# Zero rows in small matmuls, fold products a step later and four result buffers in a two-layer graph kernel

## The chip, the core and the metric

One core of a Trainium2 chip runs the whole program. The metric is the device time of one execution in microseconds; the time before is the median of 3 runs. The profile is of one further execution, with every instruction's start and length.

## What is computed

Two graph-attention layers over 10000 nodes with 512 features and 20000 edges (5000 pairs and one loop per node), then a router that sends tokens to 8 experts. Cut to what matters:

```python
def gat_conv(x, src, dst, W, att_src, att_dst, bias):
    h = (x @ W).reshape(N, HEADS, HID)             # 4 heads of 256
    a_src = jnp.sum(h * att_src, axis=-1)
    a_dst = jnp.sum(h * att_dst, axis=-1)
    e = leaky_relu(a_src[src] + a_dst[dst], 0.2)
    m = segment_max(e, dst); e = exp(e - m[dst])
    alpha = e / (segment_sum(e, dst)[dst] + 1e-16)
    return segment_sum(alpha[:, :, None] * h[src], dst).reshape(N, HEADS * HID) + bias

h = relu(gat_conv(layernorm(x), src, dst, W1, att_src1, att_dst1, b1))
h = relu(gat_conv(h, src, dst, W2, att_src2, att_dst2, b2))
x = x + h @ fcW + fcb
x = x + moe(layernorm(x), gate_w, experts)         # sinkhorn, top 1250 of each expert
```

## The kernel before

Nodes are worked in 79 tiles of 128. The work has four stages, and all five engines meet at a barrier (the semaphore `phase`) between them. Each engine has its own instruction stream, written out by hand step by step; an engine runs its stream in order, and semaphores tie the streams together. Products are done in a high and a low part of each operand, so each block of a product is three matmuls.

Stage 1 computes x @ W1 for one tile per step i: TensorE transposes tile i + 1 (L1175), then does 36 product matmuls for tile i (L1226 to L1228); VectorE normalises, ScalarE and VectorE split the transposed tile in its two parts (`high`, `low`) and copy products out (`left`, `right`), SyncE stores them. Into this stage other work is woven: counts of edges, the attention columns of W2 (VectorE, `late_columns`, steps 46 to 69), and the folding of fcW with the gate: `FOLD_STEP` is 70, and in step 70 + c, c = 0 to 7, TensorE transposes block c of fcW (`fold_turn`, L1195), ScalarE copies it to `prod` (`fold_copy`, L1007, behind `left`, `high` and `deviation` of the same step), and `products` of the same step begins with `fold(c)`, 4 matmuls of 8 columns that the profile shows as 8 (L1208), which waits for that copy. `fold(8)` does the same for fcb. GpSimd loads and splits the last weight pieces (W2, fcW), each behind a count of `fold_turn`.

Stages 2 and 3 are the two layers (`gat_layer(0)`, `gat_layer(1)`). Step i of a layer has on TensorE: the product of tile i with W2 (layer 1: 72 matmuls, L1263 to L1265) or fcW (layer 2: two parts of 24 with 264 and 256 columns, L1277 to L1279, each begun by a bias matmul of 64 rows, L1274); the transposes of tile i + 1 (`turn`, L1290); the sums over edges of tile i + 2 (`sums`, L1303 to L1305); and `own_sums`, three matmuls of 8 columns with 128, 32 and 1 rows (L1323 to L1325). VectorE adds the gathered rows (`gather`, L1868), makes low parts (`low_messages`, `low`) and in layer 2 `residual` (L1906, adds x and writes `result`), `spread_of` (variance) and `scale_of`. ScalarE then writes the normalised row beside it (`normalised`), and SyncE stores both halves to `out` and `xn_rows`. `result` has two buffers, so `residual(t, 0)` waits for the store of tile t - 2. For every batch of tiles (8 in the steady part) four steps carry extra work on VectorE (`pack_terms`, `shift_terms`, `find_shares`, `keep_shares`). GpSimd fetches attention rows and neighbour rows by indirect DMA and does one power per tile.

Stage 4 is the router and the experts; the change does not touch it.

Of the kernel before, what the change touches and what calls it, by code (L numbers as in the profile page):

```python
# [6 lines left out]
F32R = mybir.dt.float32r  # L7
BF16 = mybir.dt.bfloat16
I32 = mybir.dt.int32
# [4 lines left out]
P = 128  # L14
# [90 lines left out]
def gnn_ffn_kernel(nc, x, src, dst, W1, att_src1, att_dst1, b1, W2, att_src2, att_dst2, b2, fcW, fcb,  # L105
                   gate_w, experts, out):
    ctx = ExitStack()
    with ctx:
# [197 lines left out]
        msgq = sbg("msgq", [P, 2 * HID], F32R)  # L306
        one_rows = sbg("one_rows", [2 * C1, P], F32R)
        one_zero = sbg("one_zero", [1, 2, HEADS], F32R)
        own = sbg("own", [P, 2, H])
# [24 lines left out]

        fcb_in = gathered[0:2 * C1, 0:D + EXPERTS]
        fcb_rows = sbg("fcb_rows", [2 * C1, D + EXPERTS], F32R)
        row_int = sbg("row_int", [2 * C1, 1], I32)
        row_mask = sbg("row_mask", [2 * C1, 1])
        x_plus = sbg("x_plus", [P, 2, D])
# [29 lines left out]
        copied = sem("copied")  # L369
        stored = [sem("stored0"), sem("stored1")]  # L370
        bias_in = sem("bias_in")
        x_again_got = [sem("x_again_got0"), sem("x_again_got1")]
# [155 lines left out]
        def by_node(n, t):  # L528

            return bank((1, (2 * t + 1) % 3)[n])[:, 512 - 2 * HEADS:512]  # L530

        def folded(c):

            return bank(3 * (c % 2))[:, FOLDED + c // 2 * EXPERTS:FOLDED + (c // 2 + 1) * EXPERTS]

# [54 lines left out]
        def _(sp):  # L590
# [73 lines left out]
            def gat_layer(n):  # L664
# [16 lines left out]
                def store(t):  # L681
                    if not 0 <= t < NT:
                        return
                    if n == 0:
                        sp.wait_ge(copied, 3 * (t + 1))
                        sp.dma_start(h_rows[1][t * P:(t + 1) * P, :], result[:, t % 2, :]).then_inc(stored[t % 2], 16)
                    else:
                        sp.wait_ge(xn2_ready, t + 1)
                        rows = P if t < NT - 1 else LAST
                        sp.dma_start(out[t * P:t * P + rows, :], result[0:rows, t % 2, 0:D]).then_inc(stored[t % 2], 16)  # L690
                        sp.dma_start(xn_rows[t * P:t * P + rows, :], result[0:rows, t % 2, D:2 * D]).then_inc(stored[t % 2], 16)

# [31 lines left out]
                if n == 0:  # L724
                    sp.dma_start(fcb_in[:, 0:D], fcb.rearrange("(o n) -> o n", o=1).to_broadcast((2 * C1, D))).then_inc(small_in, 16)
                    for m in range(2):
                        sp.dma_start(bias_row[:, m, :], (b1, b2)[m].rearrange("(o n) -> o n", o=1).to_broadcast((P, H))).then_inc(bias_in, 16)
                for t in range(2):
                    own_rows(t)
                for i in range(-2, NT + 2):  # L730
# [7 lines left out]
                    for part, (when, _, last) in enumerate(ATT_STORES[1]):  # L738
                        if n == 0 and when == i:
                            att_store(1, part)  # L740
                for m in range(2):
                    sp.wait_ge(stored[m], 16 * (1 + 2 * n) * ((NT + 1 - m) // 2))
                if n == 1:
# [221 lines left out]
        def _(act):  # L965
# [52 lines left out]
            def gat_layer(n):  # L1018
# [33 lines left out]
                def normalised(t):  # L1052
                    if not 0 <= t < NT or n == 0:
                        return
                    act.wait_ge(scale_ready, t + 1)
                    act.activation(result[:, t % 2, D:2 * D], result[:, t % 2, 0:D], ACT.Identity, bias=ln_scale[:, t, 1:2], scale=ln_scale[:, t, 0:1]).then_inc(xn2_ready, 1)

# [81 lines left out]
        def _(pe):  # L1139
# [70 lines left out]
            def products(t):  # L1210
# [3 lines left out]
                if not t.early(2):  # L1214
                    pe.wait_ge(h1_left, t.n - 1)
                    pe.wait_ge(h1_right, t.n - 1)
                fold(t.n - FOLD_STEP)
                if t.early(1):
# [29 lines left out]
            def gat_layer(n):  # L1248
# [59 lines left out]
                def own_sums(t):  # L1308

                    if not 0 <= t < NT:  # L1310
                        return
                    g, b = nth_tile(n, t), batch_of(t)
                    s, j = nth_batch(n, b) % 2, t - BATCHES[b][0]
                    pe.wait_ge(alpha_ready, nth_batch(n, b) + 1)
                    if n == 0:
                        if g >= 1:
                            pe.wait_ge(own_read, g)
                        if t >= 2:
                            pe.wait_ge(copied, 3 * (t - 2) + 2)
                    elif t >= 3:  # L1320
                        pe.wait_ge(copied, 3 * NT + 2 * (t - 2))
                    shares = by_node(n, t)
                    pe.matmul(shares, hot[:, g % 2, :], beta_t[:, s, 0, j, :, :].rearrange("p v h -> p (v h)"), start=True, stop=False)  # L1323
                    pe.matmul(shares, hot_q[0:C1, g % 2, 0, :], beta_t[0:C1, s, 1, j, :, :].rearrange("p v h -> p (v h)"), start=False, stop=False)
                    pe.matmul(shares, one_rows[0:1, :], one_zero[:].rearrange("p v h -> p (v h)"), start=False, stop=True).then_inc(own_summed, 1)  # L1325

# [168 lines left out]
        def _(dve):  # L1495
# [213 lines left out]
            dve.wait_ge(small_in, 16)  # L1709
            dve.tensor_copy(fcb_in[:, D:D + EXPERTS], folded(KH)[0:2 * C1, :])  # L1710
            for k in range(KH):
# [4 lines left out]
            dve.wait_ge(consts, 2)  # L1716
            dve.tensor_scalar(row_int[:], part_no[0:2 * C1, :], C1 - 1, None, ALU.bitwise_and)
            dve.drain()
            dve.tensor_copy(one_rows[:], ones[0:2 * C1, :])
            dve.tensor_scalar(row_mask[:], row_int[:], 0.0, None, ALU.is_equal)  # L1720
            dve.drain()
            dve.tensor_scalar(one_zero[:, 0, :], ones[0:1, 0:HEADS], 1.0, None, ALU.mult)
            dve.tensor_scalar(one_zero[:, 1, :], ones[0:1, 0:HEADS], 0.0, None, ALU.mult)
            dve.tensor_scalar(fcb_rows[:], fcb_in, row_mask[:, 0:1], None, ALU.mult)
# [6 lines left out]
            def gat_layer(n):  # L1731
# [163 lines left out]
                def residual(t, part):  # L1895
# [12 lines left out]
                def variance(s, ready):  # L1908
                    dve.drain()
                    dve.bn_stats(ln2[:, 0:6], result[:, s, 0:D])  # L1910
                    dve.drain()
# [13 lines left out]
                def spread_of(t):  # L1925
                    if not 0 <= t < NT or n == 0:
                        return
                    variance(t % 2, var_ready)

# [6 lines left out]
                def overfull_tile(t, rows, count, before_it, nth):  # L1936
# [69 lines left out]
                    else:  # L2006
                        dve.wait_ge(m_x_got, 32 * own_nth + 16)
                        for part in range(2):
# [3 lines left out]
                                          gate_base[:, bass.ds(t, 1), :].rearrange("p o a -> p (o a)"), ALU.add).then_inc(m_gated, 1)  # L2012
                        variance(0, m_var)
                        dve.wait_ge(m_pow, own_nth + 1)
# [270 lines left out]
```

## Time and profile before

| | |
|---|---|
| median of 3 runs | 3267.12 us (3266.76 to 3273.33) |
| the profiled execution | 3272.16 us, its span 3270.4 us |
| TensorE busy | 2843.6 us, 87% of the span |
| VectorE busy | 2244.3 us, 69% |
| GpSimd busy | 1471.5 us, 45% |
| ScalarE busy | 1121.1 us, 34% |

Busy shares are means over stages with different limits, so they do not say what bounds a stage. The stage of a stretch is read from the lines that run in it; what a step waits for is read from the idle time in front of an instruction and from what ended it. The granted clock is the share of full speed that TensorE was allowed: 1.00 is 2.4 GHz, 0.5 is 1.2 GHz, and other values are means of the two.

### The profile page before, as it was taken

The numbers are of one execution on the slowest core, as the hardware profiler recorded it, in microseconds if no ns is written. First come the engines' busy times: TensorE is split into PE (matmuls) and PEld (weight loads), VectorE is DVE, ScalarE is ACT, GpSimd is POOL, SyncE is SP. The second block draws the span as 40 slices with busy tenths as digits, with TensorE's granted clock in tenths as the row PEclk, the third lists the DMA queues.
The fourth block names the chain that finished last, engine by engine and source line by source line (L and its number), as shares of the span: only waits on it lengthen the run. The fifth ranks groups of instructions, "written<-read, shape, count | busy, mean of one in ns | idle before, by whom it ended". The sixth has DMA issues, their size and how long they took to land.

```text
span 3270.4 us, 52412 instructions
## 1 busy us (share of the span) xinstructions
PE 2843.6 (87%) x18192; PEld 2639.0 (81%) x18193; DVE 2244.3 (69%) x5795; ACT 1121.1 (34%) x2044; POOL 1471.5 (45%) x1473
## 2 busy tenths in 40 slices
PE   8999997489999999999999468999999997117998
PEld 8999997379999999999999357888888886116776
DVE  6887782367766666666665468888878886787663
ACT  2222221133333333333332135555555553202233
POOL 6760121474443444344210665666666622005776
PEclk9999997689999999999999779999999998558999
DMA  3343552234344344434342234555555554105787
GB/s 114 121 130 126 149 154 71 68 98 115 99 122 118 103 119 118 103 115 114 115 107 84 80 106 150 164 185 175 170 164 175 163 181 150 51 0 107 136 143 131
DMA packets 219761, 400.17 MB, mean 122 GB/s; under 512 B 95782, under 2 KB 96054, under 8 KB 219488
## 3 DMA queue, kind: packets, MB, share of 16 engines
q1 hardware_dynamic: 139088, 261.43, 25.3%
q0 software_dynamic: 80400, 135.28, 18.6%
q8 instruction: 149, 2.44, 0.3%
q14 instruction: 124, 1.02, 0.1%
HBM read 290.20 MB, written 145.82 MB: 133 GB/s over the span
## 4 chain that ended last, share of the span: by engine, by line
PE 53%; DVE 17%; issue 8%; DMA 7%; POOL 6%; DVEq 6%; ACT 2%; SPq 1%; POOLq 1%; ACTq 0%
PE ps L1263 10%; PE ps L1265 9%; PE ps L1264 9%; DMA xn_rows<-result 5%; PE ps L1226 3%; PE ps L1228 3%; PE ps L1227 3%; PE ps L1290 3%; DVE act_lo L1880 2%; DVEq L1849 2%; POOL dst_att L834 2%; POOL src_att L834 2%; PE ps L1304 1%; PE ps L1305 1%; PE ps L1303 1%
## 5 line engine op out<-in xcount | busy, mean ns | idle before, releaser
L1263 PE MATMUL ps<-w_hi,act_hi 128*128 128x344 f32 x1896 | 621.9, 328 | 0.0
L1265 PE MATMUL ps<-w_hi,act_lo 128*128 128x344 f32 x1896 | 606.5, 320 | 0.0
L1264 PE MATMUL ps<-w_lo,act_hi 128*128 128x344 f32 x1896 | 605.5, 319 | 0.0
L834 POOL DMA_INDIRECT near_h<-h_rows,src_ok x158 | 160.3, 1014 | 599.3 <-DVEq L1849 562.2
L1277 PE MATMUL ps<-fc_hi,act_hi 128*128 128x256 f32 (+1 forms) x1264 | 387.4, 306 | 0.0
L834 POOL DMA_INDIRECT dst_att<-att_rows,dst_ok x316 | 344.8, 1091 | 88.7 <-issue 88.7
L834 POOL DMA_INDIRECT src_att<-att_rows,src_ok x316 | 307.1, 972 | 167.8 <-issue 95.6
L1045 ACT ACTIVATE act_hi<-ps 128x1024 fp32r<-128x1024 f32 x158 | 161.5, 1022 | 615.4 <-PE ps L1290 615.4
L1278 PE MATMUL ps<-fc_lo,act_hi 128*128 128x256 f32 (+1 forms) x1264 | 368.6, 292 | 0.0
L1279 PE MATMUL ps<-fc_hi,act_lo 128*128 128x256 f32 (+1 forms) x1264 | 368.5, 292 | 0.0
L1263 PEld LDWEIGHTS ps<-w_hi,act_hi 128*128 128x128 f32 x1896 | 357.3, 188 | 2.8
L1265 PEld LDWEIGHTS ps<-w_hi,act_lo 128*128 128x128 f32 x1896 | 357.0, 188 | 0.0
L1264 PEld LDWEIGHTS ps<-w_lo,act_hi 128*128 128x128 f32 x1896 | 356.8, 188 | 0.0
L1226 PE MATMUL ps<-w_hi,xT_hi 128*128 128x344 f32 (+1 forms) x948 | 319.0, 336 | 0.8 <-DVEq L1544 0.8
L1227 PE MATMUL ps<-w_lo,xT_hi 128*128 128x344 f32 (+1 forms) x948 | 312.1, 329 | 0.0
L1228 PE MATMUL ps<-w_hi,xT_lo 128*128 128x344 f32 (+1 forms) x948 | 311.9, 329 | 0.0
L1028 ACT ACTIVATE near_h<-near_h,alpha_t 128x256 f32<-128x256 f32 x632 | 268.0, 496 | 76.8 <-DVEq L1828 42.6
L1868 DVE SCALAR_TENSOR_TENSOR gathered<-own,own_share,ps 128x256 f32<-128x256 f32 x632 | 261.6, 476 | 31.6 <-PE ps L1305 16.9
L1880 DVE SCALAR_TENSOR_TENSOR act_lo<-ps,act_hi 128x1024 fp32r<-128x1024 f32 x158 | 193.5, 1225 | 120.9 <-ACT act_hi L1045 111.3
L1277 PEld LDWEIGHTS ps<-fc_hi,act_hi 128*128 128x128 f32 x1264 | 251.0, 199 | 21.9 <-issue 3.0
L1278 PEld LDWEIGHTS ps<-fc_lo,act_hi 128*128 128x128 f32 x1264 | 251.5, 199 | 0.0
L1279 PEld LDWEIGHTS ps<-fc_hi,act_lo 128*128 128x128 f32 x1264 | 250.2, 198 | 0.0
(386 smaller groups left out, 6235.6 us busy)
## 6 DMA issues: line engine op xcount, KB each, us to landing
own<-h_rows SPq DMA_DIRECT2D x158, 512.0 KB
h_rows<-h_out SPq DMA_DIRECT2D x79, 512.0 KB, 2.9
h_rows<-result SPq DMA_DIRECT2D x79, 512.0 KB
x_in<-in_x_dram SPq DMA_DIRECT2D x78, 256.0 KB
x_plus<-in_x_dram SPq DMA_DIRECT2D x78, 256.0 KB
out_dram<-result SPq DMA_DIRECT2D x78, 256.0 KB
xn_rows<-result SPq DMA_DIRECT2D x78, 256.0 KB
ew_raw<-in_L_ffn_experts_dram SPq DMA_DIRECT2D x8, 1024.0 KB, 13.2
```

The costliest lines, as they stand in the source:

```text
L834: pool.indirect_dma_start(out=to, out_offset=None, in_=rows_of, in_offset=bass.IndirectOffsetOnAxis(ap=index, axis=0), bounds_check=end, o ...
L1028: act.activation(near_h[:, g % 2, c], near_h[:, g % 2, c], ACT.Copy, scale=alpha_t[:, s, j * HEADS + m:j * HEADS + m + 1])
L1226: pe.matmul(cols, xT_hi[:, t.s, a], w1_hi[:, k, w], start=(k == 0), stop=False)
L1227: pe.matmul(cols, xT_hi[:, t.s, a], w1_lo[:, k, w], start=False, stop=False)
L1228: mm = pe.matmul(cols, xT_lo[:, t.s, a], w1_hi[:, k, w], start=False, stop=(k == KD - 1))
L1263: pe.matmul(cols, act_hi[:, g % 2, a], w2_hi[:, k, w], start=(k == 0), stop=False)
L1264: pe.matmul(cols, act_hi[:, g % 2, a], w2_lo[:, k, w], start=False, stop=False)
L1265: mm = pe.matmul(cols, act_lo[:, g % 2, a], w2_hi[:, k, w], start=False, stop=(k == KH - 1))
L1277: pe.matmul(cols, act_hi[:, g % 2, a], fc_hi[:, k, w], start=False, stop=False)
L1278: pe.matmul(cols, act_hi[:, g % 2, a], fc_lo[:, k, w], start=False, stop=False)
L1279: mm = pe.matmul(cols, act_lo[:, g % 2, a], fc_hi[:, k, w], start=False, stop=(k == KH - 1))
L1868: dve.scalar_tensor_tensor(gathered[:, c], own[:, g % 2, c], own_share[:, m:m + 1], head_sums(m), ALU.mult, ALU.add)
```

## The change

Fold: `fold(c)` for c = 0 to 7 is issued by `products` of step 71 + c, a step behind its transpose and copy; `fold(8)` joins the last step, and the PSUM bank of each folded block moves with it. Rows: the bias operands `one_rows` and `fcb_rows` and the own-share operands grow from 64, 32 and 1 rows to 128, with zeros in the rows that were not there; VectorE sets these up once between stages 1 and 2, and the fcb transfer writes 128 partitions. Buffers: in layer 2 `result_of(t)` takes turns over `result` and `bias_row` (not needed any more there), which makes four buffers, with four store semaphores.

```diff
-        one_rows = sbg("one_rows", [2 * C1, P], F32R)
-        one_zero = sbg("one_zero", [1, 2, HEADS], F32R)
+        one_rows = sbg("one_rows", [P, P], F32R)
+        one_zero = sbg("one_zero", [P, 2, HEADS], F32R)
...
-        fcb_in = gathered[0:2 * C1, 0:D + EXPERTS]
-        fcb_rows = sbg("fcb_rows", [2 * C1, D + EXPERTS], F32R)
+        fcb_in = gathered[:, 0:D + EXPERTS]
+        fcb_rows = sbg("fcb_rows", [P, D + EXPERTS], F32R)
...
+        first_row = sbg("first_row", [P, 1])
...
+        def result_of(t):
+
+            return (result, bias_row)[t // 2 % 2][:, t % 2, :]
+
         def folded(c):
 
-            return bank(3 * (c % 2))[:, FOLDED + c // 2 * EXPERTS:FOLDED + (c // 2 + 1) * EXPERTS]
+            return bank(3 * ((c + 1) % 2) if c < KH else 0)[:, FOLDED + c // 2 * EXPERTS:FOLDED + (c // 2 + 1) * EXPERTS]
...
-                        sp.dma_start(out[t * P:t * P + rows, :], result[0:rows, t % 2, 0:D]).then_inc(stored[t % 2], 16)
-                        sp.dma_start(xn_rows[t * P:t * P + rows, :], result[0:rows, t % 2, D:2 * D]).then_inc(stored[t % 2], 16)
+                        sp.dma_start(out[t * P:t * P + rows, :], result_of(t)[0:rows, 0:D]).then_inc(out_stored[t % 4], 16)
+                        sp.dma_start(xn_rows[t * P:t * P + rows, :], result_of(t)[0:rows, D:2 * D]).then_inc(out_stored[t % 4], 16)
...
-                    sp.dma_start(fcb_in[:, 0:D], fcb.rearrange("(o n) -> o n", o=1).to_broadcast((2 * C1, D))).then_inc(small_in, 16)
+                    sp.dma_start(fcb_in[:, 0:D], fcb.rearrange("(o n) -> o n", o=1).to_broadcast((P, D))).then_inc(small_in, 16)
...
-                for m in range(2):
-                    sp.wait_ge(stored[m], 16 * (1 + 2 * n) * ((NT + 1 - m) // 2))
+                if n == 0:
+                    for m in range(2):
+                        sp.wait_ge(stored[m], 16 * ((NT + 1 - m) // 2))
+                else:
+                    for m in range(4):
+                        sp.wait_ge(out_stored[m], 32 * ((NT + 3 - m) // 4))
...
-                fold(t.n - FOLD_STEP)
+                fold(t.n - FOLD_STEP - 1)
+                if t.n == NT - 1:
+                    fold(KH)
...
-                    pe.matmul(shares, hot_q[0:C1, g % 2, 0, :], beta_t[0:C1, s, 1, j, :, :].rearrange("p v h -> p (v h)"), start=False, stop=False)
-                    pe.matmul(shares, one_rows[0:1, :], one_zero[:].rearrange("p v h -> p (v h)"), start=False, stop=True).then_inc(own_summed, 1)
+                    pe.matmul(shares, hot_q[:, g % 2, 0, :], beta_t[:, s, 1, j, :, :].rearrange("p v h -> p (v h)"), start=False, stop=False)
+                    pe.matmul(shares, one_rows[:], one_zero[:].rearrange("p v h -> p (v h)"), start=False, stop=True).then_inc(own_summed, 1)
...
+            dve.tensor_scalar(first_row[:], part_no[:], 0.0, None, ALU.is_equal)
...
+            dve.memset(row_mask[2 * C1:P, :], 0.0)
+            dve.tensor_scalar(one_zero[:, 0, :], ones[:, 0:HEADS], first_row[:, 0:1], None, ALU.mult)
+            dve.tensor_scalar(one_zero[:, 1, :], ones[:, 0:HEADS], 0.0, None, ALU.mult)
+            dve.tensor_scalar(beta_t[:].rearrange("p s c j v h -> p (s c j v h)"), iota[:, 0:1].to_broadcast((P, 4 * BATCH_MOST * 2 * HEADS)), 0.0, None, ALU.mult)
+            dve.drain()
...
-                        if t >= 2:
-                            dve.wait_ge(stored[t % 2], 16 * ((NT + 1 - t % 2) // 2) + 32 * (t // 2))
+                        if t >= 4:
+                            dve.wait_ge(out_stored[t % 4], 32 * (t // 4))
...
-                    dve.tensor_tensor(result[:, t % 2, c], bank(q % 3)[:, 0:D // 2], x_plus[:, t % 2, c], ALU.add).then_inc(copied, 1)
+                    dve.tensor_tensor(result_of(t)[:, c], bank(q % 3)[:, 0:D // 2], x_plus[:, t % 2, c], ALU.add).then_inc(copied, 1)
```

## Rows read from the trace of the kernel before

**Rows 1.** Stretches: bounds; busy us of TensorE, weight loads, VectorE, ScalarE, GpSimd; clock; DMA.

```profile
1985.00:2745.00 760.00, 703.80 (x4776) 630.15 (x4776) 619.37 (x1681) 402.75 (x700) 423.20 (x433) 0.96 0.55 169
702.00:1800.00 1098.00, 1098.00 (x6931) 1056.82 (x6930) 712.15 (x1532) 381.55 (x685) 405.40 (x409) 1.00 0.40 110
...
499.00:603.00 104.00, 86.84 (x446) 85.01 (x446) 21.75 (x80) 14.74 (x35) 8.25 (x6) 0.78 0.18 59
```

**Rows 2.** TensorE in time order, stage 1: start, length, operation, idle before and releaser.

```profile
443.88 0.40 PE L1226 MATMUL ps<-w_hi,xT_hi 128*128 128x344 f32 x1
...
449.69 0.60 PE L1175 MATMUL ps<-ident,x_norm 128*128 128x128 f32 x4
...
548.25 0.60 PE L1175 MATMUL ps<-ident,x_norm 128*128 128x128 f32 x4
548.69 0.60 PE L1195 MATMUL ps<-ident,stage 128*128 128x128 f32 x4
552.28 1.84 PE L1208 MATMUL ps<-gate_c,prod 128*128 128x8 f32 x8 [3.00 <-ACT prod L1007]
...
588.05 1.03 PE L1208 MATMUL ps<-gate_c,prod 128*128 128x8 f32 x8 [1.09 <-ACT prod L1007]
588.93 0.41 PE L1226 MATMUL ps<-w_hi,xT_hi 128*128 128x344 f32 x1
589.18 0.32 PE L1227 MATMUL ps<-w_lo,xT_hi 128*128 128x344 f32 x1
```

**Rows 3.** Waits of the whole span: who for whom, total us, times, longest.

```profile
PE ps L1208 <- ACT prod L1007: 26.2, 8, 9.1
```

**Rows 4.** TensorE, ScalarE and VectorE in time order, stage 1's last ten steps.

```profile
487.92 0.60 PE L1195 MATMUL ps<-ident,stage 128*128 128x128 f32 x4
...
496.85 0.58 ACT L1007 ACTIVATE prod<-ps 128x512 f32<-128x512 f32 x1
...
603.09 0.51 DVE L1620 COPY h_out<-ps 128x336 f32<-128x336 f32 x1 [5.96 <-PE ps L1228]
```

**Rows 5.** VectorE in time order, behind the set-up between stages 1 and 2.

```profile
621.71 0.18 DVE L1751 TENSOR_TENSOR edge_terms<-src_att,dst_att 128x16 f32<-128x16 f32 x1 [6.71 <-DMA dst_att<-att_rows,dst_ok]
```

**Rows 6.** TensorE in time order, one step of layer 1.

```profile
1209.67 0.27 PE L1324 MATMUL ps<-beta_t,hot_q 32*128 32x8 f32 x1
1209.80 0.25 PE L1325 MATMUL ps<-one_zero,one_rows 1*128 1x8 f32 x1
1209.98 0.42 PE L1263 MATMUL ps<-w_hi,act_hi 128*128 128x344 f32 x1
1210.24 0.32 PE L1264 MATMUL ps<-w_lo,act_hi 128*128 128x344 f32 x1
```

**Rows 7.** TensorE in time order, one step of layer 2.

```profile
2266.16 0.39 PE L1304 MATMUL ps<-msg_lo,hot 128*128 128x512 f32 x1
2266.39 0.39 PE L1305 MATMUL ps<-msgq,hot_q 128*128 128x512 f32 x1
2266.71 0.38 PE L1274 MATMUL ps<-fcb_rows,one_rows 64*128 64x256 f32 x1
2267.02 0.39 PE L1277 MATMUL ps<-fc_hi,act_hi 128*128 128x256 f32 x1
2267.25 0.28 PE L1278 MATMUL ps<-fc_lo,act_hi 128*128 128x256 f32 x1
2267.37 0.28 PE L1279 MATMUL ps<-fc_hi,act_lo 128*128 128x256 f32 x1
```

**Rows 8.** Waits of VectorE from 1985 to 2745 us.

```profile
DVE result L1906 <- DMA xn_rows<-result: 46.8, 41, 3.9
DVE gathered L1868 <- PE ps L1305: 15.9, 22, 1.5
...
DVE att L1905 <- PE ps L1279: 5.7, 6, 1.1
```

**Rows 9.** Waits of GpSimd from 1985 to 2745 us.

```profile
POOL ln L865 <- DVE ln L1914: 197.8, 66, 8.8
```

More of the change, by code:

```diff
@@ L333, in gnn_ffn_kernel @@
         m_msg = result[:, 1, :]
-        fcb_in = gathered[0:2 * C1, 0:D + EXPERTS]
-        fcb_rows = sbg("fcb_rows", [2 * C1, D + EXPERTS], F32R)
-        row_int = sbg("row_int", [2 * C1, 1], I32)
-        row_mask = sbg("row_mask", [2 * C1, 1])
+        fcb_in = gathered[:, 0:D + EXPERTS]
+        fcb_rows = sbg("fcb_rows", [P, D + EXPERTS], F32R)
+        row_int = sbg("row_int", [P, 1], I32)
+        row_mask = sbg("row_mask", [P, 1])
+        first_row = sbg("first_row", [P, 1])
         x_plus = sbg("x_plus", [P, 2, D])
@@ L370, in gnn_ffn_kernel @@
         stored = [sem("stored0"), sem("stored1")]
+        out_stored = [sem(f"out_stored{n}") for n in range(4)]
         bias_in = sem("bias_in")
@@ L1055, in normalised @@
                     act.wait_ge(scale_ready, t + 1)
-                    act.activation(result[:, t % 2, D:2 * D], result[:, t % 2, 0:D], ACT.Identity, bias=ln_scale[:, t, 1:2], scale=ln_scale[:, t, 0:1]).then_inc(xn2_ready, 1)
+                    act.activation(result_of(t)[:, D:2 * D], result_of(t)[:, 0:D], ACT.Identity, bias=ln_scale[:, t, 1:2], scale=ln_scale[:, t, 0:1]).then_inc(xn2_ready, 1)
                 def overfull_tile(t, rows, count, before_it, nth):
@@ L1709, in _ @@
             dve.wait_ge(small_in, 16)
-            dve.tensor_copy(fcb_in[:, D:D + EXPERTS], folded(KH)[0:2 * C1, :])
+            dve.tensor_copy(fcb_in[:, D:D + EXPERTS], folded(KH))
             for k in range(KH):
@@ L1716, in _ @@
             dve.wait_ge(consts, 2)
-            dve.tensor_scalar(row_int[:], part_no[0:2 * C1, :], C1 - 1, None, ALU.bitwise_and)
+            dve.tensor_scalar(row_int[:], part_no[:], C1 - 1, None, ALU.bitwise_and)
+            dve.tensor_scalar(first_row[:], part_no[:], 0.0, None, ALU.is_equal)
             dve.drain()
-            dve.tensor_copy(one_rows[:], ones[0:2 * C1, :])
+            dve.tensor_copy(one_rows[:], ones[:])
             dve.tensor_scalar(row_mask[:], row_int[:], 0.0, None, ALU.is_equal)
             dve.drain()
-            dve.tensor_scalar(one_zero[:, 0, :], ones[0:1, 0:HEADS], 1.0, None, ALU.mult)
-            dve.tensor_scalar(one_zero[:, 1, :], ones[0:1, 0:HEADS], 0.0, None, ALU.mult)
+            dve.memset(row_mask[2 * C1:P, :], 0.0)
[3 more added lines that the diff above has]
+            dve.drain()
             dve.tensor_scalar(fcb_rows[:], fcb_in, row_mask[:, 0:1], None, ALU.mult)
@@ L1901, in residual, with variance @@
                         dve.wait_ge(x_again_got[t % 2], 16 * (t // 2 + 1))
-                        if t >= 2:
-                            dve.wait_ge(stored[t % 2], 16 * ((NT + 1 - t % 2) // 2) + 32 * (t // 2))
+                        if t >= 4:
+                            dve.wait_ge(out_stored[t % 4], 32 * (t // 4))
                     if part == 1:
                         dve.tensor_tensor(gates[:, t, :], bank(q % 3)[:, D // 2:D // 2 + EXPERTS], gate_base[:, t, :], ALU.add)
-                    dve.tensor_tensor(result[:, t % 2, c], bank(q % 3)[:, 0:D // 2], x_plus[:, t % 2, c], ALU.add).then_inc(copied, 1)
-                def variance(s, ready):
+                    dve.tensor_tensor(result_of(t)[:, c], bank(q % 3)[:, 0:D // 2], x_plus[:, t % 2, c], ALU.add).then_inc(copied, 1)
+                def variance(rows, ready):
                     dve.drain()
-                    dve.bn_stats(ln2[:, 0:6], result[:, s, 0:D])
+                    dve.bn_stats(ln2[:, 0:6], rows)
                     dve.drain()
@@ L1927, in spread_of @@
                         return
-                    variance(t % 2, var_ready)
+                    variance(result_of(t)[:, 0:D], var_ready)
                 def scale_of(t):
@@ L2012, in overfull_tile @@
                                           gate_base[:, bass.ds(t, 1), :].rearrange("p o a -> p (o a)"), ALU.add).then_inc(m_gated, 1)
-                        variance(0, m_var)
+                        variance(result[:, 0, 0:D], m_var)
                         dve.wait_ge(m_pow, own_nth + 1)
```

## The prediction, made before the changed kernel ran

> **What bounds the kernel now.** I read the chain of waits first, then busy time and granted clock by stretch, then the waits of each engine inside a stretch, last the instruction rows of single steps. The chain is mostly TensorE's product lines, and one transfer stands out in it: the store of xn_rows. Three stretches matter [rows 1]. From 499 to 603 us (the end of the x @ W1 stage) TensorE's clock averages 0.78 of full speed. From 702 to 1800 us (layer 1) TensorE is busy all the time at full clock, VectorE for 712 of 1098 us. From 1985 to 2745 us (layer 2) TensorE is busy 704 of 760 us and VectorE 619. So there are three separate sums, one for each part of the change.
>
> **1. Fold products a step later.** Before, `products(t)` begins with `fold(t - 70)`, which needs ScalarE's copy of the block that TensorE transposed just ahead of it in the same step. ScalarE takes that copy only behind `deviation`, which waits for VectorE's statistics; the reader sees TensorE stand 3.00 us ahead of L1208 [rows 2]. This occurs 8 times, 26.2 us in all, the longest 9.1 us [rows 3]. The mean clock of 0.78 says that stops cost more than their idle time: part of the stretch runs at 1.2 GHz instead of 2.4 GHz.
>
> A step later, block c is asked for when its copy is most of a step old. From the first block transpose, begun at 487.92 and done at 488.4 [rows 4], TensorE then has this work, priced by rows without a stop [rows 2]: 9 x 36 products, one step's being 449.69 - 443.88 = 5.81, so 52.3; 7 transposes at 548.69 - 548.25 = 0.44, so 3.1; 7 block transposes of the same four matmuls, 3.1; 9 folds of 8 short matmuls at 588.93 - 588.05 = 0.88, so 7.9. Sum 66.4. One wait remains at the head, because VectorE, and ScalarE behind it, are still late from the attention columns: `fold_turn(1)` needs the copy that ends at 497.43 [rows 4], while TensorE would be there at 488.4 + 5.8 + 0.4 = 494.6. That is 2.8 us. With 69.2 us the last product ends at 557.6; before, VectorE picks it up at 603.09 [rows 4]. **Gain 45 us.** A fold starts 552.28 - 548.25 = 4.0 us into its step now, and a step will last 0.44 + 0.44 + 0.88 + 5.81 = 7.6 us, so the copy stays covered; without that cover each step would get its 3.00 us back. SyncE's stores and loads run per tile and follow the tiles; GpSimd waits for block transposes before it stages the last two fcW pieces, and these come earlier. If the wait at the head drops the clock for one or two stretches, that costs some 3 to 8 us; if VectorE turns up sooner, I gain 2. So 37 to 47.
>
> All engines wait for the end of this stage, so the gain passes on whole. Behind it VectorE's set-up grows by a compare, a memset, a wide multiply by zero and a drain, and the fcb transfer doubles. Both are costed at nothing: VectorE then stands 6.71 us for the attention rows that GpSimd fetches [rows 5]. Without that cover it would be 1 to 2 us, once.
>
> **2. All rows in the own-share matmuls (layer 1).** From L1324 to the second product matmul the starts are 0.13, 0.18 and 0.26 us apart, together 0.57 [rows 6]. Short 128-row matmuls start 0.88 / 8 = 0.11 apart [rows 2], a product 5.81 / 36 = 0.16 after the one before. The trace has no short 128-row matmul of this type behind another, so I bound it. With 0.11 twice and 0.25 for the first product (what is seen behind a fold [rows 2], which is of another type) it is 0.47; with 0.10 twice and 0.16 it is 0.36. The gain is 0.10 to 0.21 per tile; I take the middle, 0.15, as neither row is nearer. Layer 1 waits for TensorE alone, so 79 tiles give **12 us** (8 to 17).
>
> Speaking for it, in the Trainium skill, TensorEngine Tiling (Array Packing), Key Properties: a change of the tiling mode drains TensorE. By that rule the gaps vanish whole, which is the upper end.
>
> **3. Bias rows and four result buffers (layer 2).** First TensorE. Around the 64-row bias matmul the starts are 0.32, 0.31 and 0.23 apart; between full-row ones they are 0.23 (512 columns) and 0.12 (256) [rows 7]. So each bias matmul costs 0.09 + 0.19 + 0.11 = 0.39 beyond its work, two a tile make 0.77. The own shares add little here, as one of the two follows them. For the 70 tiles of the stretch TensorE has 54 us less: 704 - 54 = 650.
>
> Then VectorE. `residual(t, 0)` waits until the store of tile t - 2 has landed, and that store starts only behind `scale_of`, ScalarE's `normalised` and SyncE's issue. Of the 760 us VectorE stands 46.8 for this store and 15.9 + 5.7 = 21.6 for TensorE [rows 8]. The rest, 692 us, is its own instructions and their spacing. That is above TensorE's 650, so VectorE sets the end after the change, and 692 is the floor. With four buffers `residual` asks for the store of tile t - 4, two steps older than one whose wait was at most 3.9 us, while a tile takes some 10. So the 46.8 go. Of the 21.6 I take a third off: TensorE arrives earlier, but in tiles without batch work the two engines will run almost in step. Sum 54 us; the floor gives 68. The lower end is a store wait of which half turns into waits for GpSimd or ScalarE, 25. GpSimd stands 197.8 us of the stretch waiting for VectorE [rows 9], so on average it has room. The ends of the layer, outside the stretch, hold a few more store waits: 3 us. Layer 2: **57 us** (28 to 71).
>
> No new wait is added. SyncE waits at the end of the layer for four counts instead of two, on the same last stores; routing is untouched.
>
> **Sum.** 45 + 12 + 57 = 114 us. The profiled execution took 3272.16 us, 5.0 above the median of the runs (3267.12). Against it the sum gives 3158, against the median 3153, which I predict. The low ends together (73) give 3194, the high ends (135) 3132.
>
> **Rivals.**
> *Rows are free.* The gaps may come from short streams and not from the change of row count: then part 2 and the bias give nothing, TensorE keeps its 704 us, and the buffers alone bring layer 2 from 760 to about 730, as 704 of TensorE and 692 of VectorE leave little to take. 45 + 30 + 3 = 78, time 3189. For it: the product behind a fold also is late, 0.25 instead of 0.16, at full rows [rows 2]. Against it: 0.31 us behind a bias matmul whose own columns take 0.12 [rows 7]. The Trainium skill, TensorE: Matmul & The Clock Gate, LDWEIGHTS, says that a weight load takes the same time with 32 rows as with 128, by which zeros in more rows would neither cost nor save.
>
> *The wait changes its name.* In layer 2 the engines are close, and VectorE gets only 25 us. 45 + 12 + 28 = 85, time 3182. For it: after the change TensorE (650) and VectorE (692) are within 6%, and each needs the other in every tile. Against it: ScalarE is busy 403 of 760 us [rows 1], and GpSimd waits for VectorE, not the other way round [rows 9].
>
> *The clock stays low in the folds.* Only the 26.2 us of idle go. 26 + 12 + 57 = 95, time 3172. Against it: hardly any idle is left to lower it.
>
> *Slower.* One mechanism: with less work TensorE idles in the long batch steps of layer 2 and is granted 1.2 GHz there for so long that it becomes the bound. Its 650 us stand at a mean clock of 0.96 [rows 1], that is 624 at full speed. It gives everything back when layer 2's stretch reaches 760 + 60 = 820, a mean clock of 0.76; at 0.74 the stretch takes 843 and the kernel 3290. Against it: idle would be 56 of 706 us, 8%, and it is 56 of 760, 7%, now.
>
> *It does not do what it says* would need the folds to wait still; their semaphore count is that of a copy one step old, so it has no share of its own beyond the clock case.
>
> **How the numbers follow.** Forecast 0.65 (own range 3135 to 3175), wait renamed 0.18, rows free 0.07, low clock in the folds 0.05, slower 0.05. The range 3132 to 3194 takes in the bounds of the three parts and the next three cases, and leaves out the slower one and the tails. 0.2% (6.5 us) is about what a measurement of this kernel can tell from no change. All cases but the last are faster by more than that: faster 0.95; the last splits into slower 0.04 and same 0.01.
>
> **What would show it.** Part 1: no wait of L1208 for the copy but the first, a mean clock above 0.95 where the folds run, the last product near 558 us. Part 2: L1324 to the second product in 0.36 to 0.47 us, and layer 1 shorter by 8 to 17 us. Part 3: no wait of `residual` for xn_rows, 0.12 us behind the bias matmul, VectorE's waits under 20 us where they are 68 now. The prediction is wrong if the folds' steps stay near 13 us, or if VectorE's store wait comes back at about the same length for GpSimd's power, ScalarE's messages or TensorE.

## The result, and the profile after

The changed kernel takes 3150.81 us (median of 4 runs, 3144.99 to 3153.27); the kernel before, run beside it, 3266.94 us (4 runs). The ratio is 0.9643 [0.9617, 0.9669], a gain of 116 us. Its profiled execution took 3153.27 us with a span of 3151.5 us.

Where the time went is read stage by stage from the two traces. The last copy of the x @ W1 stage starts at 603.09 us before and at 558.58 after; layer 1 is taken from its first `act_lo` to the first of layer 2, layer 2 from its first `act_lo` to its last, that of tile 79.

| stretch | before | after | gain | foretold |
|---|---|---|---|---|
| x @ W1, to its last copy | 603.1 | 558.6 | 44.5 | 45 |
| layer 1 | 1134.0 | 1118.5 | 15.5 | 12 |
| layer 2 | 953.7 | 898.7 | 55.0 | 57 |
| router and experts, untouched | 523.4 | 520.1 | 3.3 | 0 |

The untouched last row is a warning on precision: it lay between 514 and 525 us in all the profiles of this study, so a single execution carries some 5 us that have nothing to do with the change. Layer 1 is sharper: it took 1132.0 to 1135.7 us in the four profiles of this study without the full rows, and 1118.1 to 1120.6 in the seven with all of them. Layer 2 is not: with the same code for it, experiments 1 and 5 took 948.2 and 942.7 us where this profile of the kernel before has 953.7. The changed kernel took 898.7 in both of its profiles, so layer 2's gain is 44 to 55 us, and the table has the upper end.

Stretches of the changed kernel (bounds; busy us of TensorE, weight loads, VectorE, ScalarE, GpSimd; clock; DMA), which answer to [rows 1]; the first holds one tile's products less than its counterpart there (1099 matmuls of L1289 against 1116 of L1277):

```profile
1930.00:2627.00 697.00, 639.65 (x4717) 608.12 (x4716) 614.11 (x1663) 396.90 (x691) 427.10 (x429) 0.96 0.58 182
658.00:1735.00 1077.00, 1077.00 (x6891) 1044.47 (x6890) 710.77 (x1527) 380.31 (x681) 408.73 (x409) 1.00 0.41 112
499.00:558.00 59.00, 59.00 (x398) 58.88 (x397) 21.46 (x79) 13.46 (x32) 7.53 (x5) 0.97 0.33 104
```

In the last line TensorE is busy all of the 59 us and its mean clock is 0.97, where it was busy 86.84 of 104 us at 0.78. In the first, TensorE has 639.65 us for some 69 tiles, which is 649 for 70; 650 was foretold. Layer 1 is full of TensorE work as before, only shorter.

TensorE in time order (start, length, operation, idle before and releaser), which answers to [rows 2]; L1218 is the fold, L1205 the block transpose:

```profile
495.67 0.63 PE L1185 MATMUL ps<-ident,x_norm 128*128 128x128 f32 x4 [1.70 <-DVE xT_lo L1623]
497.34 0.63 PE L1205 MATMUL ps<-ident,stage 128*128 128x128 f32 x4 [1.04 <-ACT prod L1017]
497.80 0.96 PE L1218 MATMUL ps<-gate_c,prod 128*128 128x8 f32 x8
...
501.45 0.49 PE L1239 MATMUL ps<-w_lo,xT_hi 128*128 128x344 f32 x1
501.73 0.49 PE L1240 MATMUL ps<-w_hi,xT_lo 128*128 128x344 f32 x1
...
502.91 0.32 PE L1240 MATMUL ps<-w_hi,xT_lo 128*128 128x344 f32 x1
503.07 0.32 PE L1238 MATMUL ps<-w_hi,xT_hi 128*128 128x344 f32 x1
...
505.95 0.60 PE L1185 MATMUL ps<-ident,x_norm 128*128 128x128 f32 x4
506.38 0.60 PE L1205 MATMUL ps<-ident,stage 128*128 128x128 f32 x4
506.82 0.96 PE L1218 MATMUL ps<-gate_c,prod 128*128 128x8 f32 x8
...
513.44 0.60 PE L1185 MATMUL ps<-ident,x_norm 128*128 128x128 f32 x4
```

The fold follows the transpose without a stop, and a step takes 513.44 - 505.95 = 7.49 us (7.6 foretold). The two waits at 495.67 and 497.34, together 2.74 us, are what is left at the head (2.8 foretold); 1.70 of it falls ahead of the tile's own transpose and not of the block's. This stop does lower the clock for a while: behind it the products start some 0.29 us apart, and from 502.29 on 0.16.

VectorE in time order, from the end of the stage to layer 1, which answers to [rows 4] and [rows 5]:

```profile
558.58 0.51 DVE L1632 COPY h_out<-ps 128x336 f32<-128x336 f32 x1 [6.84 <-PE ps L1240]
...
569.32 0.29 DVE L1738 TENSOR_SCALAR beta_t<-iota 128x256 fp32r<-128x256 f32 x1
...
576.81 0.17 DVE L1767 TENSOR_TENSOR edge_terms<-src_att,dst_att 128x16 f32<-128x16 f32 x1 [5.50 <-DMA dst_att<-att_rows,dst_ok]
```

The new set-up work is there (the wide multiply by zero took 0.29 us), and VectorE still waits 5.50 us behind it for the attention rows (6.71 before). It was costed at nothing, and none of it reached the end: the wait only got 1.2 us shorter.

TensorE, one step of layer 1, which answers to [rows 6], and one of layer 2, which answers to [rows 7]:

```profile
1200.43 0.17 PE L1335 MATMUL ps<-beta_t,hot 128*128 128x8 f32 x1
1200.45 0.25 PE L1336 MATMUL ps<-beta_t,hot_q 128*128 128x8 f32 x1
1200.57 0.25 PE L1337 MATMUL ps<-one_zero,one_rows 128*128 128x8 f32 x1
1200.68 0.40 PE L1275 MATMUL ps<-w_hi,act_hi 128*128 128x344 f32 x1
1200.92 0.32 PE L1276 MATMUL ps<-w_lo,act_hi 128*128 128x344 f32 x1
...
2189.35 0.39 PE L1317 MATMUL ps<-msgq,hot_q 128*128 128x512 f32 x1
2189.58 0.28 PE L1286 MATMUL ps<-fcb_rows,one_rows 128*128 128x256 f32 x1
2189.70 0.28 PE L1289 MATMUL ps<-fc_hi,act_hi 128*128 128x256 f32 x1
2189.82 0.28 PE L1290 MATMUL ps<-fc_lo,act_hi 128*128 128x256 f32 x1
```

From L1336 to the second product (L1276) it is 0.47 us, as the slow end of the bound had it. Around the bias matmul the starts are 0.23, 0.12 and 0.12 apart, where they were 0.32, 0.31 and 0.23: the 0.39 us extra are gone whole.

Waits in the stretch 1930 to 2627 us (engine, line, waited for: total us, times, longest), which answer to [rows 8] and [rows 9]:

```profile
DVE msg_lo L1861 <- ACT msg_hi L1045: 5.2, 9, 0.7
DVE gathered L1884 <- PE ps L1317: 4.5, 8, 1.1
DVE att L1921 <- PE ps L1291: 0.7, 2, 0.4
...
POOL ln L875 <- DVE ln L1930: 144.6, 46, 8.0
```

The store wait of `residual` is gone from the list, VectorE waits 5.2 us for TensorE in the two rows that had 21.6 before, and 5.2 us for ScalarE are new. GpSimd still waits 144.6 us for VectorE, so it has room.

### The profile page after: what moved, and what is told of

Read it like the earlier page. It is cut to its first block, busy times and chain, and to the rows that moved or that the text cites. A ratio compares the mean times of both kernels' runs of the same rounds, so it can differ in the third digit from the quotient of the medians.

```text
span 3151.5 us, 52415 instructions
## 1 busy us (share of the span) xinstructions
PE 2741.9 (87%) x18191; PEld 2595.5 (82%) x18193; DVE 2241.9 (71%) x5798; ACT 1119.6 (36%) x2044; POOL 1478.6 (47%) x1473
## 4 chain that ended last, share of the span: by engine, by line
PE 55%; DVE 19%; issue 7%; POOL 7%; DVEq 6%; DMA 3%; ACT 2%; POOLq 1%; ACTq 0%; SPq 0%
PE ps L1275 10%; PE ps L1277 9%; PE ps L1276 9%; PE ps L1238 3%; PE ps L1240 3%; PE ps L1239 3%; PE ps L1302 3%; DVE act_lo L1896 2%; DVE gathered L1884 2%; POOL src_att L844 2%; POOL dst_att L844 2%; POOL out_dram L966 2%; DVE msg_lo L1861 1%; DVEq L1865 1%; PE ps L1316 1%
## 5 line engine op out<-in xcount | busy, mean ns | idle before, releaser
L1275 PE MATMUL ps<-w_hi,act_hi 128*128 128x344 f32 x1896 | 620.3, 327 | 0.0
L1277 PE MATMUL ps<-w_hi,act_lo 128*128 128x344 f32 x1896 | 606.0, 320 | 0.0
L1276 PE MATMUL ps<-w_lo,act_hi 128*128 128x344 f32 x1896 | 605.5, 319 | 0.0
L1289 PE MATMUL ps<-fc_hi,act_hi 128*128 128x256 f32 (+1 forms) x1264 | 368.7, 292 | 0.0
L1275 PEld LDWEIGHTS ps<-w_hi,act_hi 128*128 128x128 f32 x1896 | 357.8, 189 | 1.5
L1276 PEld LDWEIGHTS ps<-w_lo,act_hi 128*128 128x128 f32 x1896 | 357.1, 188 | 0.0
L1277 PEld LDWEIGHTS ps<-w_hi,act_lo 128*128 128x128 f32 x1896 | 357.0, 188 | 0.0
L1238 PE MATMUL ps<-w_hi,xT_hi 128*128 128x344 f32 (+1 forms) x948 | 311.5, 329 | 0.8 <-DVEq L1556 0.8
L1289 PEld LDWEIGHTS ps<-fc_hi,act_hi 128*128 128x128 f32 x1264 | 251.5, 199 | 3.2
```

The lines of the kernel that those rows point to most:

```text
L1238: pe.matmul(cols, xT_hi[:, t.s, a], w1_hi[:, k, w], start=(k == 0), stop=False)
L1275: pe.matmul(cols, act_hi[:, g % 2, a], w2_hi[:, k, w], start=(k == 0), stop=False)
L1276: pe.matmul(cols, act_hi[:, g % 2, a], w2_lo[:, k, w], start=False, stop=False)
L1277: mm = pe.matmul(cols, act_lo[:, g % 2, a], w2_hi[:, k, w], start=False, stop=(k == KH - 1))
L1289: pe.matmul(cols, act_hi[:, g % 2, a], fc_hi[:, k, w], start=False, stop=False)
```

## The experiments

The theory (T): the three parts are three separate gains; the fold's part is idle time and low clock together; the rows' part is the change of row count among matmuls; in layer 2 the store wait and TensorE's bias extra must both go, and VectorE is the floor. Its rivals are those of the prediction, above all that the rows are free, that a wait only changes its name, and that something else than the wait was worth the layer's gain. Each time stands beside runs of the kernel before on the same chip.

**1. The fold alone**, in the kernel before:

```diff
...
-                fold(t.n - FOLD_STEP)
+                fold(t.n - FOLD_STEP - 1)
+                if t.n == NT - 1:
+                    fold(KH)
```

> The kernel before with the fold products a step later and nothing else. My account of part 1: the eight stops of TensorE in front of the folds go but the first, and with them the half-speed clock, so the kernel is 45 us (1.4%) shorter, 37 to 47, all of it ahead of the first barrier; layers 1 and 2 last as long as before. Rival, that the copy is late anyway (the stop moves to the next block transpose): under 15 us. Rival, that only idle time goes and the clock stays low: 26 us.

3217.2 against 3259.97 us, ratio 0.9877 [0.9857, 0.9898]. That is 43 us. In the trace the stage ends at 558.2 us, 44.9 earlier, and both layers are within 6 us of before (1135.7 and 948.2). The windows row of the folds' stretch:

```profile
499.00:558.00 59.00, 59.00 (x399) 58.76 (x397) 19.94 (x75) 13.45 (x32) 7.52 (x5) 0.98 0.31 104
```

Part 1 is worth its 45 us of the stage alone. That the folds stay at a low clock is refuted by 0.98.

**2. The full rows alone**, in the kernel before:

```diff
-                    pe.matmul(shares, hot_q[0:C1, g % 2, 0, :], beta_t[0:C1, s, 1, j, :, :].rearrange("p v h -> p (v h)"), start=False, stop=False)
-                    pe.matmul(shares, one_rows[0:1, :], one_zero[:].rearrange("p v h -> p (v h)"), start=False, stop=True).then_inc(own_summed, 1)
+                    pe.matmul(shares, hot_q[:, g % 2, 0, :], beta_t[:, s, 1, j, :, :].rearrange("p v h -> p (v h)"), start=False, stop=False)
+                    pe.matmul(shares, one_rows[:], one_zero[:].rearrange("p v h -> p (v h)"), start=False, stop=True).then_inc(own_summed, 1)
...
-        fcb_rows = sbg("fcb_rows", [2 * C1, D + EXPERTS], F32R)
+        fcb_rows = sbg("fcb_rows", [P, D + EXPERTS], F32R)
...
```

> The kernel before with 128 rows in the bias and own-share matmuls and nothing else. My account: layer 1 waits for TensorE alone, so it gains what the changed kernel gained there, some 15 us (14.08 to 13.89 us a tile); in layer 2 the loop through the store of two tiles ago sets the pace, not TensorE, so there at most 10 us more: 15 to 25 us in all. Rival, that TensorE's rows set layer 2's pace and the buffers do nothing: 15 + 54, some 70 us. Rival, that rows are free: 0.

3240.43 against 3259.97 us, ratio 0.9934 [0.9921, 0.9948]. Layer 1 takes 1120.6 us (13.4 less), so "rows are free" is refuted. Layer 2 takes 942.1, 11.6 less than in the profile of the kernel before, but hardly less than the 942.7 of experiment 5, whose layer 2 is that of the kernel before: a gain of the rows alone in layer 2 is not shown by the traces. By the times, 19.5 us in all less 13.4 in layer 1 leave some 6.

**3. The four buffers alone**, in the kernel before:

```diff
...
+        def result_of(t):
+
+            return (result, bias_row)[t // 2 % 2][:, t % 2, :]
+
...
-                        if t >= 2:
-                            dve.wait_ge(stored[t % 2], 16 * ((NT + 1 - t % 2) // 2) + 32 * (t // 2))
+                        if t >= 4:
+                            dve.wait_ge(out_stored[t % 4], 32 * (t // 4))
...
```

> The kernel before with four result buffers in layer 2 and nothing else. My account: VectorE's 47 us of waiting for stores go, but TensorE's 704 us in the stretch are then the next bound, above VectorE's 692, so 25 to 40 us; together with fold alone and rows alone that is less than the whole change, as rows pay in layer 2 only once the buffers are there. Rival, that the store was no bound (TensorE was): under 8 us. Rival, that VectorE alone is the bound once the store is gone: 55 us or more.

3240.74 against 3259.97 us, ratio 0.9941 [0.9928, 0.9955]. 19.2 us is less than the 25 to 40 expected. Layer 2 takes 932.6 us, 10 to 21 less than its 942.7 to 953.7 without the buffers. VectorE's waits in the layer's steady part, first with full rows alone (experiment 2, 1985 to 2730 us), then with four buffers alone (this one, 1985 to 2720 us):

```profile
DVE result L1911 <- DMA xn_rows<-result: 47.8, 47, 3.7
...
DVE gathered L1873 <- PE ps L1306: 4.5, 5, 1.1
DVE att L1910 <- PE ps L1280: 2.9, 4, 1.6
```

```profile
DVE gathered L1877 <- PE ps L1314: 30.8, 43, 1.6
...
DVE att L1914 <- PE ps L1288: 6.6, 7, 1.1
...
DVE result L1915 <- PE ps L1288: 3.8, 23, 0.2
DVE bias_row L1915 <- PE ps L1288: 2.6, 14, 0.3
```

With the rows alone TensorE comes in time (7.4 us of waits for it) but the store wait stays at 47.8. With the buffers alone the store wait is gone and waits for TensorE are 43.8 us. In the kernel before they were 23.0, the two rows of [rows 8] and this one:

```profile
DVE result L1906 <- PE ps L1279: 1.4, 9, 0.2
```

So some 21 of the store's 46.8 us changed their name there, as the rival had it. Neither part gets at the gain alone: by their times the fold, the rows and the buffers give 42.8, 19.5 and 19.2 us, 82 in all, and the whole change 116. The 35 us between them come only when rows and buffers are there together: fold and rows without the longer wait give 61 (experiment 4), which is no more than their sum.

**4. Everything changed, but the wait for tile t - 2 kept**, in the changed kernel, which tells the wait from all else that the four buffers bring:

```diff
-                        if t >= 4:
-                            dve.wait_ge(out_stored[t % 4], 32 * (t // 4))
+                        if t >= 2:
+                            dve.wait_ge(out_stored[(t - 2) % 4], 32 * ((t - 2) // 4 + 1))
```

> The changed kernel, with its four buffers, but residual still waits for the store of tile t - 2, as with two. My account: the wait itself is the cost, so layer 2 goes back to its old length or nearly, and what is left is fold and rows in layer 1: 60 to 70 us under the kernel before, 45 to 55 over the changed kernel. Rival, that other buffers help by something else than the wait (addresses, traffic): as fast as the changed kernel.

3198.91 against 3259.97 us, ratio 0.9809 [0.9795, 0.9824]. Layer 2 takes 945.2 us. VectorE's waits, 1930 to 2670 us:

```profile
DVE result L1922 <- DMA xn_rows<-bias_row: 23.6, 20, 3.4
DVE bias_row L1922 <- DMA xn_rows<-result: 20.9, 24, 1.8
```

44.5 us of waiting and 945.2 - 898.7 = 46.5 us of layer 2 come back together. The wait is the cost; that new addresses and semaphores bring anything does not show.

**5. The fold's wait filled with work that nobody uses**, in the kernel before: if the low clock has a price of its own, this wins it back while the wait stays.

```diff
...
+FILL = 28
...
+                if 0 <= t.n - FOLD_STEP < KH:
+                    for _ in range(FILL):
+                        pe.matmul(bank(3 * t.s + 2)[:, 360:488], zero_b[:, 0:P], zero_b[:, 0:P], start=True, stop=True)
```

> The kernel before with 28 matmuls of 128 columns on a constant zero tile, into unused PSUM columns, put in front of each of the eight folds that wait for ScalarE's copy. The wait stays; TensorE only works through most of it. It parts idle time from clock. My account: of the 45 us that the later fold gives, 26 are idle and the rest, some 18, is the half-speed clock behind each stop; with the wait filled the clock stays up, so this kernel is 12 to 18 us shorter than before although it does more work. Rival, that the clock in this stretch falls for another reason or costs nothing: no gain, or a loss of a few us.

3247.47 against 3264.47 us, ratio 0.995 [0.9936, 0.9964]. The stage ends at 585.1 us, 18.0 earlier. The windows row of the folds' stretch, then TensorE in time order, one step:

```profile
499.00:585.00 86.00, 79.30 (x639) 78.01 (x637) 21.73 (x79) 14.74 (x35) 8.29 (x6) 0.97 0.22 72
```

```profile
550.34 1.73 PE L1220 MATMUL ps<-zero_b 128*128 128x128 bf16 x28
553.41 1.06 PE L1209 MATMUL ps<-gate_c,prod 128*128 128x8 f32 x8 [1.34 <-ACT prod L1008]
```

The fold is as late behind its block transpose as before: from the last transposing matmul to the fold's start it is 28.6 us over the eight steps, 28.4 in the kernel before. But with 28 matmuls on zeros in this time the mean clock is 0.97 instead of 0.78, a step in the middle takes 10.65 us instead of 13.66, and the stage is 18 us shorter. So the 45 us are about 26 of waiting [rows 3] and 18 of the 1.2 GHz that the stops brought on: 44 together.

**6. VectorE made lighter in layer 2**, in the changed kernel, by 0.82 us a tile. The output then lacks a correction. It tells whether VectorE alone is the floor.

```diff
-                    dve.tensor_tensor(msgq[low_part, :], near_q[low_part, g % 2, :], msgq[low_part, :].bitcast(F32), ALU.subtract)
+                    if n == 0:
+                        dve.tensor_tensor(msgq[low_part, :], near_q[low_part, g % 2, :], msgq[low_part, :].bitcast(F32), ALU.subtract)
```

> The changed kernel, leaving out in layer 2 the low part of msgq on VectorE (0.82 us a tile with its spacing), so the output lacks that correction. It asks who sets the pace now. If VectorE sets it in every tile: 0.82 x 79, some 65 us less. My account after the two traces: tiles without batch work run at 8.59 us, which is TensorE's own time, and only the three or four tiles of eight with batch work wait for VectorE, so 25 to 40 us less. Rival, that GpSimd or ScalarE sets the pace: under 10 us.

3129.57 against 3264.47 us, ratio 0.9586 [0.957, 0.9602]; experiment 8, on the same chip and with the changed kernel's work, took 3153.8. That is 24 us, just under the 25 to 40 expected, of 65 (79 x 0.82) that VectorE was spared; layer 2 takes 877.9 us, 20.8 less. VectorE's waits, 1930 to 2606 us:

```profile
DVE gathered L1885 <- PE ps L1317: 36.1, 41, 1.2
...
DVE att L1922 <- PE ps L1291: 12.2, 9, 1.7
DVE act_lo L1897 <- ACT act_hi L1055: 10.7, 54, 0.5
```

Its waits for TensorE are 48.3 us, 5.2 in the changed kernel. The tiles tell where. Of every 8, four have little batch work around them and still take 8.59 us from one `act_lo` to the next, 8.60 to 8.67 in the changed kernel, and TensorE holds them: its matmuls start there without a gap. The three tiles with the most batch work got 0.7 to 1.0 us shorter, and the one behind them 0.7 longer (medians of 10.57 and 11.27), as TensorE has to catch up. VectorE's lead as a bound was smaller than what was taken away.

**7. The bias matmuls of layer 2 left out**, in the changed kernel, so that the output lacks fcb; the same question from TensorE's side:

```diff
-                    pe.matmul(cols, one_rows[:], fcb_rows[:, w], start=True, stop=False)
...
-                        pe.matmul(cols, act_hi[:, g % 2, a], fc_hi[:, k, w], start=False, stop=False)
+                        pe.matmul(cols, act_hi[:, g % 2, a], fc_hi[:, k, w], start=(k == 0), stop=False)
```

> The changed kernel without the two bias matmuls per tile in layer 2, so the output lacks fcb (0.12 us each, 19 us of TensorE's time in 79 tiles). If TensorE alone held the tiles without batch work: 0.25 x some 45 tiles, 11 us less. My account: TensorE at 8.59 us and VectorE at 8.66 us a tile are level there, so taking it from TensorE alone gives under 5 us.

3159.98 against 3264.47 us, ratio 0.9683 [0.9668, 0.9698]: no gain at all over experiment 8 (3153.8). The windows row of the stretch, to be read against the same stretch of the changed kernel above:

```profile
1930.00:2627.00 697.00, 629.86 (x4563) 595.98 (x4562) 611.15 (x1654) 396.02 (x690) 426.38 (x429) 0.95 0.58 182
```

TensorE is busy 9.8 us less in the same 697 us, its waits for VectorE at the transposes (L1301) grow from 57.4 to 66.5 us, and layer 2 takes 900.5 us instead of 898.7. Here VectorE is the floor. Why the time is even 6 us above that of experiment 8 stays open; the traces' layers do not show it.

**8. The wait for tile t - 3**, in the changed kernel:

```diff
-                        if t >= 4:
-                            dve.wait_ge(out_stored[t % 4], 32 * (t // 4))
+                        if t >= 3:
+                            dve.wait_ge(out_stored[(t - 3) % 4], 32 * ((t - 3) // 4 + 1))
```

> The changed kernel with four buffers, where residual waits for the store of tile t - 3. My account: the store misses its time by 1 to 4 us with two buffers, and a tile takes 8.6 us or more, so one tile more is enough and the fourth buffer gives nothing: as fast as the changed kernel within 5 us. Rival, that stores come in late by more than a tile when traffic is dense: 10 us or more slower.

3153.8 against 3264.47 us, ratio 0.9657 [0.9643, 0.9672]; layer 2 takes 899.7 us. Three buffers would have done; the fourth brings nothing.

**9. The changed kernel once more**, as the base of the last two:

> The changed kernel again, beside the two below on the same chip, so that they can be compared with it: 0.964 of the kernel before, 3150 us or near.

3148.0 against 3259.53 us, ratio 0.9655 [0.9633, 0.9678]; layer 1 takes 1119.5 us.

**10. One own-share matmul back at 32 rows**, in the changed kernel, to see which change of row count costs:

```diff
-                    pe.matmul(shares, hot_q[:, g % 2, 0, :], beta_t[:, s, 1, j, :, :].rearrange("p v h -> p (v h)"), start=False, stop=False)
+                    pe.matmul(shares, hot_q[0:C1, g % 2, 0, :], beta_t[0:C1, s, 1, j, :, :].rearrange("p v h -> p (v h)"), start=False, stop=False)
```

> The changed kernel with the middle own-share matmul back at 32 rows (the last one keeps 128). The row counts along the stream then change twice a tile (128 to 32 to 128) instead of three times as before, or not at all as in the changed kernel. If each change of the count costs the same: two thirds of layer 1's 15 us come back, 10 us; layer 2 a few us more where TensorE holds the tiles. If the single-row matmul was the costly one: under 5 us in all.

3167.53 against 3259.53 us, ratio 0.9715 [0.9693, 0.9737], 19.5 us over experiment 9 where 10 and a few were expected. Layer 1 takes 1133.0 us, so its whole gain is lost, and layer 2 takes 905.8, 7.1 more. TensorE in time order, one step:

```profile
1204.07 0.17 PE L1335 MATMUL ps<-beta_t,hot 128*128 128x8 f32 x1
1204.16 0.27 PE L1336 MATMUL ps<-beta_t,hot_q 32*128 32x8 f32 x1
1204.36 0.27 PE L1337 MATMUL ps<-one_zero,one_rows 128*128 128x8 f32 x1
1204.50 0.41 PE L1275 MATMUL ps<-w_hi,act_hi 128*128 128x344 f32 x1
1204.74 0.32 PE L1276 MATMUL ps<-w_lo,act_hi 128*128 128x344 f32 x1
```

From L1335 to L1276 it is 0.67 us again, 0.49 in the changed kernel, though only one of the two matmuls is short. The price is for leaving the full row count and coming back to it, once a tile; the step from 32 rows to 1 added nothing. What a 1-row matmul alone would cost was not run.

**11. A version that might beat both**: the third own-share matmul of layer 1 left out, its 1 added by VectorE, in the changed kernel.

```diff
...
+                    mm = pe.matmul(shares, hot_q[:, g % 2, 0, :], beta_t[:, s, 1, j, :, :].rearrange("p v h -> p (v h)"), start=False, stop=(n == 0))
+                    if n == 0:
+                        mm.then_inc(own_summed, 1)
+                    else:
+                        pe.matmul(shares, one_rows[:], one_zero[:].rearrange("p v h -> p (v h)"), start=False, stop=True).then_inc(own_summed, 1)
...
+                    if n == 0:
+                        dve.drain()
+                        dve.tensor_scalar(own_share[:], own_share[:], 1.0, None, ALU.add)
```

> The changed kernel, in layer 1 without the third own-share matmul; VectorE adds the constant 1 instead, by one small operation a tile (the result is the same). My account: in layer 1 only TensorE sets the pace, a short 128-row matmul takes 0.11 us of it, and VectorE has a third of its time free, so 79 x 0.11 = 9 us less than the changed kernel. Rival, that what counts is the switch from long products to short ones and not their number: 0 to 3 us. Rival, that own_share comes later and holds gather up: slower.

3146.54 against 3259.53 us, ratio 0.9651 [0.9629, 0.9673]; experiment 9 has 0.9655, so the times don't tell the two apart. In the trace layer 1 takes 1111.6 us, 7.9 less than in experiment 9, which is 79 x 0.10 us: the matmul's place in the stream. TensorE in time order:

```profile
1195.38 0.17 PE L1335 MATMUL ps<-beta_t,hot 128*128 128x8 f32 x1
1195.41 0.25 PE L1336 MATMUL ps<-beta_t,hot_q 128*128 128x8 f32 x1
1195.52 0.40 PE L1275 MATMUL ps<-w_hi,act_hi 128*128 128x344 f32 x1
```

It is the lowest time of a kernel that does all the work, but by no more than the measurement is uncertain.

## Why the prediction was right, and where it was not

The time, 3150.81 us, is 2 us from the forecast of 3153, and the sum of gains 116 us against 114. That it is so near is luck in part: layer 1 gave 3.5 us more than foretold, layer 2 2 to 13 less, and the untouched last stage 3.3 of its own. By its steps:

**Part 1** held as worked out: step length, wait at the head and stage end are those foretold, experiment 1 shows the 45 us alone, and experiment 5 splits them. The wait at the head lowered the clock, as the low end allowed for, but that cost about 1.4 us (11 products 0.29 instead of 0.16 apart) and not 3 to 8. Counting the work without stops from rows at full clock gave the gain of the clock with it; the 26.2 us of the wait row alone would have missed 18.

**Part 2** was mis-sized: 0.15 us a tile and 12 us were foretold; 15.5 us were measured, and the median tile went from 14.08 to 13.89 us. The failing step is where the sum began, at L1324. Its bound from there on held at the slow end: 0.47, which is a gain of 0.10 and would have been 8 us. But the first switch of row count also delays the start of the 32-row matmul behind the 128-row one: from L1323 to L1324 it was 0.10 us in the kernel before, as it is in experiment 10 (medians of the layer's steps), and is 0.03 now. The row of the kernel before, ahead of those in [rows 6]:

```profile
1209.57 0.17 PE L1323 MATMUL ps<-beta_t,hot 128*128 128x8 f32 x1
```

I had not counted that gap of 0.07, and it outweighs what the middle of the bound was too high. The Trainium skill, TensorEngine Tiling (Array Packing), Key Properties, has the change of tiling mode drain TensorE. No run shows whether a 32-row matmul counts as such a change; the rows agree as far as that it costs, 0.67 against 0.49 us in experiment 10. They do not bear out the upper end that I had tied to that rule: product L1276 still starts 0.24 us behind L1275 with all rows equal.

**Part 3** came to 44 to 55 us where 57 was foretold. Most of its terms hold: TensorE is at 649 for 70 tiles, the store wait vanished, and experiment 4 gives 46.5 us back for it. The 0.77 us a tile for two bias matmuls is right in sum: tiles that TensorE holds take 9.35 us with the buffers alone (experiment 3) and 8.59 with both (experiment 6). But only the bias matmul behind the 512-column sums costs 0.39. Behind the own shares the starts around it were 0.315 and 0.229 us and are 0.206 and 0.122, which is 0.22, and the rest comes from the own shares themselves, which the prediction took to add little. What was too simple is the step "VectorE sets the end after the change, and 692 is the floor", which compared totals of the stretch. It does set the end in total (experiment 7: less on TensorE brings nothing), but the margin over TensorE is small: of 65 us less on VectorE only 24 reach the end, 20.8 in the layer's trace (experiment 6), as its waits for TensorE grow from 5.2 to 48.3 us. By the totals alone, 692 - 650 = 42 us should have come through: the two engines take turns at setting the end from tile to tile, so the smaller total begins to bound the layer long before the larger one has come down to it.

**The rivals.** "Rows are free" is refuted by experiments 2 and 10; its price for the buffers alone, 30 us, was too high as well, for it was 10 to 21 in the layer (experiment 3). The weight loads before do last alike, 0.181 us with 32 rows and 0.188 with 128; what the short matmuls cost is in the starts of the matmuls. "The wait changes its name" is refuted for the whole change, but nearly half of the wait does it in experiment 3, with the buffers alone. "The clock stays low" is refuted by 0.97. "Slower" needed a mean clock of 0.76 in layer 2; it is 0.96 as before.

## What to carry to other kernels

Where two engines are close, look at what each wait would turn into before pricing a part: rows and buffers alone made the kernel 19.5 and 19.2 us faster, and with the fold's 42.8 this is 82 of the 116 us of the whole change, so trying them one by one would have understated both. A stop of TensorE that recurs at every step is priced from the work without stops at full clock, not from the wait row; here that is 45 us against 26. Short matmuls inside a stream of full-row ones were better filled up with zeros here than left at 32 or 64 rows, and all of them, not some: one 32-row matmul left over took back the whole gain of layer 1.

## What the hardware showed that was not expected

One 32-row matmul among full-row ones cost a tile as much as one of 32 rows and one of 1 row together (0.67 us from the first own-share matmul to the second product in either case). And the start of a short matmul behind a switch is late already: 0.10 us behind the full-row matmul of the same width, 0.03 without the switch. Matmuls on zeros that keep TensorE busy ahead of a wait were a gain by themselves, 18.0 us of the stage, as the granted clock stayed at 0.97 and not 0.78.
